# Two-layer fused kernel on one core: attention weights of the scan split ahead of their transposition, the next state ahead of it on TensorE, and changes outside the scan

## The chip, the core and the metric

One Trainium2 chip, one core of it. The metric is the device time of the whole program in microseconds. The kernel before took 1162.68 us (median of 3 runs, 1162.34 to 1164.6). The execution that the profiler recorded took 1161.85 us, and its span from first to last instruction is 1160.1 us.

## The reference, cut to what matters

The input `x` has 64 samples of 64 tokens of 128 channels. Four sublayers follow, each on a layer-normalised `x` and added back to it.

```
x = x + scan_rnn(LN(x), cond, ctx)        # attention in a recurrence over 64 steps
x = x + moe16(LN(x))                      # 16 experts, top 2, capacity 8 a sample
x = x + slot_attention(cond, ctx, LN(x))  # 3 iterations
x = x + moe8(LN(x))                       # 8 experts, top 2, dense

def step(h, x):                           # scan_rnn, each sample
    aw      = softmax(concat(x, h) @ W_attn.T + b_attn)       # 64 weights
    applied = aw @ enc                                        # 64 x 128
    comb    = relu(concat(x, applied) @ W_comb.T + b_comb)
    h_new   = tanh(comb @ W_ih.T + b_ih + h @ W_hh.T + b_hh)
    out     = h_new @ W_out.T + b_out     # kept at 0 once mean(x) == 0 was seen
```

In moe16 a token goes to its two best experts, at the place that its rank among the sample's tokens of that expert gives; ranks of 8 and more are dropped. The result is gathered back with the two gate probabilities.

## The kernel before, in words

The 4096 tokens lie in 32 tiles of 128 partitions, in 8 groups of 4 tiles. Every engine runs its own hand-ordered list of instructions and waits on counting semaphores. `own(...)` issues an instruction and waits for it, `own.do(...)` doesn't wait, `after(eng, name, k)` waits until the step `name` has been done for group k, `prime(eng, name)` first drains the engine and then gives the credits that let the others start. `phase_end` is a meeting of all engines.

The stages, by their place in the profiled span (us):

- 0 to 55.5, preparation. DVE normalises `x`, PE turns it, ACT keeps the turned tiles in two forms (L1583 in fp16, L1584 in fp32), DVE computes the low fp16 part (`low_x`, L1465). A bound on the context (`ctxmax`, one reduction over 128x4096, L1489) scales the weights; then PE folds the context with `W_comb` (`fold`, L1662 and L1667), ACT and DVE split the result in two fp16 parts. Eight groups of logits of `x` follow (L1688), with the router's folded weights computed between them (L1694 to L1702).
- 55.5 to 418, the scan. The 64 samples are two groups of 32, a and b, which take turns: one call of `pair(a, ta_, b, tb_, ...)` on each engine finishes a step of a, starts the next one of a, and does the attention of b. The loop has 63 turns of two calls.
- 418 to 464.9, the output of the scan: for each group of tiles PE computes the output and the first router logits together (`hidden_out`, L999 to L1004), ACT copies the logits, DVE adds the output to X and takes its statistics, POOL makes the roots (L464 to L467) and combines the logits (L477 to L482).
- 464.9 to 485, routing. 485 to 502.5, dispatch: DVE builds one-hot places tile by tile (L607, L612), PE gathers with them (L1046), ACT keeps the result. 502.5 to 536, the 16 experts. 536 to 563, collection: PE turns the one-hot weights (L1088) that DVE builds (L661 to L664), three groups of them ahead of time (`AHEAD`).
- 563 to 859, slot attention. 859 to the end, moe8 (L1208, L1201), which PE can start once ACT and DVE have primed `ffn_silu` and `prod`.

In a call of `pair` before, the order on PE is: the transposition of b's weights (L1722, fp32, by a product with `odd_even`), the hidden state of a (L1727 on the high part of `comb`, L1730 on the low part), the logits of a from x (L1734) and from h (L1736, behind the tanh), the attention of b (32 products, L1712), `W_hh` (L1744) and `W_cx` (L1750). ACT computes exp (L1628), the normalised weights in fp32 (L1631), and three tanh (L1635 to L1638). DVE computes the reciprocal of the sum (L1532), the combination in two parts (L1535 to L1538), the two fp16 parts of the turned weights (L1542 and L1543), for 32 steps a mask of a tile (L1545), the maximum (L1549) and the low part of h (L1553).

Of the kernel before, what the change touches and what calls it, by code (L numbers as in the profile page):

```python
# [32 lines left out]
P = 128  # L33
# [66 lines left out]
def program(nc, d, out):  # L100
    ctx = ExitStack()
    with ctx:
# [8 lines left out]
        def sem(name):  # L111
# [21 lines left out]
               for i in range(2)]  # L133
# [40 lines left out]
        odd_even = sb("odd_even", [BG, 2, BG])  # L174
# [20 lines left out]
        ctxmax, scol, b_cs = (sb(n, [P, 1]) for n in ("ctxmax", "scol", "b_cs"))  # L195
# [9 lines left out]
        weight, nmax, esum, rsum = (  # L205
            [sb(f"{n}{g}", [BG] + more) for g in range(2)] for n, more in (
                ("weight", [NS]), ("nmax", [1]), ("esum", [1]), ("rsum", [1])))
# [27 lines left out]
        WoX, b_outX = (ring[3][1][:, i * EX:(i + 1) * EX] for i in range(2))  # L235
# [9 lines left out]
        (m1, m2, i1, i2, sd1, sd2, sc1, sc2, ra, rb, rc, rd) = (rt[:, i, :] for i in range(12))  # L245
# [52 lines left out]
        ahead = R7[:, 0:AHEAD * 512]  # L298
# [173 lines left out]
        def pool_rest(pool, own):  # L472
            prime(pool, "a_rstd")
            def first_logits(n, u):
                js = slice(n * TPG, (n + 1) * TPG)
                pool.wait_ge(S("logits_kept"), 2 + n + 1)
# [3 lines left out]
                ln_rstd(pool, own, "a", 0, n, n, u)  # L480
# [4 lines left out]
            phase_end(pool, 4)  # L485
            phase_end(pool, 5)
# [16 lines left out]
            after(pool, "weights_turned", AHEAD - 1)  # L503
# [58 lines left out]
        def dve_rest(dve, own):  # L562
# [3 lines left out]
            def add_output(n, u):  # L566
                after(dve, "y", n)
                after(dve, "logits_kept", n)
                for q in range(TPG):
                    j = n * TPG + q  # L570
                    own.do(stt(one(X, j), bank[2 * u + q // 2][:, q % 2 * EX:q % 2 * EX + C], keep[:, ds(j, 1)], one(X, j),
                               ALU.mult, ALU.add))
                own.sync_apart()
                ln_stats(dve, own, "a", 0, n, n, u, X)
# [12 lines left out]
            for k, (oh, i, sd, sc) in enumerate(((oh1, i1, sd1, sc1), (oh2, i2, sd2, sc2))):  # L587
# [7 lines left out]
                own(stt(sc, i, float(CAP), rc, ALU.mult, ALU.add))  # L595
                own(tsc(sc, sc, 100.0 * CAP, None, ALU.add))
                own(stt(sd, sc, 1.0, rb, ALU.add, ALU.mult))
                own(tsc(sd, sd, -1.0, None, ALU.add))
# [3 lines left out]

            def places(n, u):
                after(dve, "dispatched", n - 2)
                for q in range(TPG):
                    j = n * TPG + q
                    own.do(tsc(ring[2][u][:, q * C:(q + 1) * C], iota[:], sd1[:, ds(j, 1)], None, ALU.is_equal))  # L607
                own.sync()
                for q in range(TPG):
                    j = n * TPG + q  # L610
                    cs = slice(q * C, (q + 1) * C)
                    last = stt(ring[1][u][:, cs], iota[:], sd2[:, ds(j, 1)], ring[2][u][:, cs], ALU.is_equal, ALU.add)  # L612
                last.then_inc(S("places"), 1)

            in_order((places, 0))
            phase_end(dve, 5)

# [8 lines left out]

            dve.wait_ge(s_ctxk, 16)
            ctx_stats(0)
            ctx_stats(1)
            for p in range(E0 // 2):  # L630
# [8 lines left out]
                for j in range(2 * p, min(2 * p + 2, AHEAD * TPG)):  # L639
                    cs, ws = slice(j % TPG * C, (j % TPG + 1) * C), slice(j * C, (j + 1) * C)  # L640
                    own.do(tsc(ahead[:, ws], iota[:], sc1[:, j:j + 1], m1[:, j:j + 1], ALU.is_equal, ALU.mult))
                    own.do(tsc(ring[2][0][:, cs], iota[:], sc2[:, j:j + 1], m2[:, j:j + 1], ALU.is_equal, ALU.mult))
                    if j % TPG == TPG - 1:
                        ws = slice(j // TPG * 512, (j // TPG + 1) * 512)
                        own.sync()
                        tt(ahead[:, ws], ahead[:, ws], ring[2][0][:], ALU.add)
# [8 lines left out]
            def weights(n, u):  # L655
                if n >= AHEAD + 2:
                    after(dve, "weights_turned", n - 2)
                for q in range(TPG):
                    j = n * TPG + q
                    cs = slice(q * C, (q + 1) * C)  # L660
                    own.do(tsc(ring[0][u][:, cs], iota[:], sc1[:, ds(j, 1)], m1[:, ds(j, 1)], ALU.is_equal, ALU.mult))  # L661
                    own.do(tsc(ring[1][u][:, cs], iota[:], sc2[:, ds(j, 1)], m2[:, ds(j, 1)], ALU.is_equal, ALU.mult))
                own.sync()
                tt(ring[0][u][:], ring[0][u][:], ring[1][u][:], ALU.add).then_inc(S("weights"), 1)  # L664
# [57 lines left out]
            def attn(k, n, u):  # L722
                done(dve, "attn_exp", k)
                own(dve.reciprocal(tb4[u][:], sm[u][:]))
                for q in range(TPG):
                    cs = slice(q * NS, (q + 1) * NS)
                    last = tsc(ring[4][u][:, cs], ring[4][u][:, cs], tb4[u][:, q:q + 1], EPS_ATTN,  # L727
                               ALU.mult, ALU.add)
                last.then_inc(S("attn"), 1)
# [33 lines left out]
            def f_logits(k, n, u):  # L763
# [5 lines left out]
                     (affine, 6, "M"), (attn, 6, "A"), (update, 7, "A"), (add_mlp, 4, "M"))  # L769
            after(dve, "f_logits_kept", NG - 1)  # L770
# [11 lines left out]
            prime(dve, "y_added")  # L782
            prime(dve, "prod", lead=2 * FC)
# [27 lines left out]
        def act_rest(act, own):  # L811
            prime(act, "a_z", "logits_kept")
# [624 lines left out]
        def _(dve):  # L1437
# [78 lines left out]
            for n in range(NG):  # L1516
                ew_low(n)
                if n + 2 < NG:
                    low_x(n + 2)
# [289 lines left out]
```

## Time and profile before

| | us |
|---|---|
| median of 3 runs | 1162.68 |
| the profiled execution | 1161.85 |
| its span | 1160.1 |
| PE busy | 956.2 (82%) |
| weight loads busy | 754.2 (65%) |
| DVE busy | 774.4 (67%) |
| ACT busy | 566.4 (49%) |
| POOL busy | 504.9 (44%) |

PE, PEld, DVE, ACT and POOL are TensorE's products, its weight loads, VectorE, ScalarE and GpSimd. The busy shares are means over stages that are limited by different things. The mean granted TensorE clock over the span is 0.752 of full speed; it has two levels, 0.5 and 1.0 (1.2 and 2.4 GHz). Of the chain that ended last, 30% of the span is PE, 16% DVE and 7% POOL.

### The profile page before, as it was taken

The numbers are of one execution on the slowest core, as the hardware profiler recorded it, in microseconds if no ns is written. First come the engines' busy times: TensorE is split into PE (matmuls) and PEld (weight loads), VectorE is DVE, ScalarE is ACT, GpSimd is POOL, SyncE is SP. The second block draws the span as 40 slices with busy tenths as digits, with TensorE's granted clock in tenths as the row PEclk, the third lists the DMA queues.
The fourth block names the chain that finished last, engine by engine and source line by source line (L and its number), as shares of the span: only waits on it lengthen the run. The fifth ranks groups of instructions, "written<-read, shape, count | busy, mean of one in ns | idle before, by whom it ended". The sixth has DMA issues, their size and how long they took to land.

```text
span 1160.1 us, 33506 instructions
## 1 busy us (share of the span) xinstructions
PE 956.2 (82%) x10789; PEld 754.2 (65%) x10789; DVE 774.4 (67%) x3165; ACT 566.4 (49%) x1787; POOL 504.9 (44%) x1033
## 2 busy tenths in 40 slices
PE   2899999999999997677817667567569999999998
PEld 1777777777777775424605445454458888888887
DVE  7755555565555544887799989899945555555555
ACT  2444444444444434256568888788652222222222
POOL 3198777777775315022385665847940000000000
PEclk9955555555555555698968878878659999999999
DMA  5000000000000010204000000000000000000000
GB/s 190 1 1 0 0 0 0 0 0 0 0 0 0 0 55 1 73 1 181 2 1 2 1 1 2 1 2 1 1 1 2 9 9 9 9 0 9 9 9 9
DMA packets 3880, 17.17 MB, mean 15 GB/s; under 512 B 1008, under 2 KB 1136, under 8 KB 3056
## 3 DMA queue, kind: packets, MB, share of 16 engines
q1 hardware_dynamic: 3824, 16.52, 3.7%
q8 instruction: 23, 0.38, 0.1%
q14 instruction: 33, 0.27, 0.1%
HBM read 14.42 MB, written 2.10 MB: 14 GB/s over the span
## 4 chain that ended last, share of the span: by engine, by line
PE 30%; DVE 16%; POOL 7%; issue 3%; ACT 3%; ACTq 0%; DVEq 0%; POOLq 0%; PEldq 0%
PE bank L1208 15%; PE bank L1201 10%; DVE bn L453 3%; DVE R L739 2%; POOL rs L466 2%; POOL rs L517 1%; DVE mv L457 1%; DVE ring L727 1%; POOL ring L526 1%; DVE ring L612 1%; DVE R L746 1%; POOL nm L464 1%; POOL ve L465 1%; DVE attn_top L716 1%; PE bank L1062 1%
## 5 line engine op out<-in xcount | busy, mean ns | idle before, releaser
L984 ACT ACTIVATE ring<-bank 128x512 f32<-128x512 f32 x128 | 76.5, 598 | 217.0 <-PE bank L1208 210.5
L1208 PE MATMUL bank<-zT_high_,weights_halves 128*128 x512 | 165.6, 405 | 6.5 <-DVEq L320 3.3
L803 DVE TENSOR_TENSOR ring<-ring,bank 128x512 f32<-128x512 f32 x128 | 88.1, 688 | 68.3 <-PE bank L1208 47.5
L1712 PEld LDWEIGHTS bank<-awb,W1B 128*128 128x128 f16 x4096 | 119.0, 104 | 22.2 <-issue 21.5
L1712 PE MATMUL bank<-awb,W1B 128*128 128x4 f16 x4096 | 129.6, 167 | 0.4 <-DVE awb L1543 0.4
L1201 PEld LDWEIGHTS bank<-W1B,ring 128*128 128x128 f32 x1024 | 123.1, 192 | 4.6
L1201 PE MATMUL bank<-W1B,ring 128*128 128x128 f32 x1024 | 123.4, 275 | 0.0
L791 DVE SCALAR_TENSOR_TENSOR X<-bank,R,X 128x128 f32 x256 | 72.1, 345 | 65.0 <-PE bank L1201 65.0
L1208 PEld LDWEIGHTS bank<-zT_high_,weights_halves 128*128 128x128 f32 x512 | 93.1, 191 | 24.0 <-issue 7.2
L1208 PE MATMUL bank<-zT_low,weights_halves 128*128 x256 | 101.0, 394 | 0.0
L1635 ACT ACTIVATE h<-bank,b_h 128x32 f32<-128x32 f32 x128 | 36.7, 287 | 111.3 <-PE bank L1730 111.3
L1549 DVE TENSOR_REDUCE nmax<-bank 32x1 f32<-32x64 f32 x128 | 27.2, 212 | 71.9 <-PE bank L1736 71.9
L517 POOL TENSOR_TENSOR rs<-ve,mhalf 128x4 f32<-128x4 f32 x64 | 72.1, 1127 | 5.3
L1172 PE MATMUL bank<-wsq,ring 128*128 128x128 f32 x192 | 34.2, 332 | 43.6 <-ACT ring L955 43.6
L1722 PE MATMUL bank<-odd_even,weight 32*64 32x32 f32 x512 | 54.0, 292 | 19.1 <-ACT weight L1631 2.0
L1128 PE MATMUL bank<-ident,ring 128*128 128x128 f32 x224 | 45.6, 340 | 27.1 <-ACT ring L932 24.6
L1128 PEld LDWEIGHTS bank<-ident,ring 128*128 128x128 f32 x224 | 33.5, 176 | 46.9 <-ACT ring L932 26.4
L1722 PEld LDWEIGHTS bank<-odd_even,weight 32*64 32x64 f32 x512 | 40.6, 199 | 35.8 <-issue 34.0
L932 ACT ACTIVATE ring<-R,rs 128x128 f32<-128x128 f32 x192 | 61.3, 402 | 2.5 <-POOL rs L517 2.4
L453 DVE BATCH_NORM_STATS2 bn<-R 128x6 f32<-128x128 f32 x288 | 61.9, 278 | 0.8
L1172 PEld LDWEIGHTS bank<-wsq,ring 128*128 128x128 f32 x192 | 28.8, 230 | 49.2 <-ACT ring L955 48.7
L1628 ACT ACTIVATE bank<-bank,nmax 32x64 f32<-32x64 f32 x128 | 34.3, 268 | 48.5 <-DVE nmax L1549 48.5
(395 smaller groups left out, 2307.2 us busy)
## 6 DMA issues: line engine op xcount, KB each, us to landing
X<-x_dram SPq DMA_DIRECT2D x4, 512.0 KB, 5.7
R<-ctxT_dram SPq DMA_DIRECT2D x1, 2048.0 KB, 12.5
R<-ctx_tok_dram SPq DMA_DIRECT2D x1, 2048.0 KB, 7.7
R<-condb_dram SPq DMA_DIRECT2D x1, 2048.0 KB, 7.9
W1B<-wgu_dram SPq DMA_DIRECT2D x1, 2048.0 KB, 13.2
out_dram<-X SPq DMA_DIRECT2D x8, 256.0 KB, 2.0
W1B<-wgf_dram SPq DMA_DIRECT2D x1, 1024.0 KB, 4.6
W1B<-wdn_dram SPq DMA_DIRECT2D x1, 1024.0 KB, 15.2
```

The lines of the kernel that those rows point to most:

```text
L453: own.do(dve.bn_stats(bn6[w][u][:, q], one(src, n * TPG + q)))
L517: root = pool.tensor_tensor(rs[0][u][:], ve[0][u][:], mhalf[:], ALU.pow)
L791: own.do(stt(one(X, j), bank[6 + e % 2][:, q * C:(q + 1) * C], one(cw, j)[:, e:e + 1], one(X, j), ALU.mult, ALU.add))
L803: tt(ring[2 + f][e % 2][:], ring[f][e % 2][:], bank[2 + f][:], ALU.mult).then_inc(S("prod"), 1)
L932: last = act.activation(dst, src, ACT.Copy, scale=rs[0][u][:, q:q + 1])
L984: act.activation(ring[f][e % 2][:], bank[f][:], ACT.Silu).then_inc(S("ffn_silu"), 1)
L1128: last = pe.transpose(bank[u][:, q * C:(q + 1) * C], src, ident[:])
L1172: last = mm(bank[4 + u][:, q * C:(q + 1) * C], ring[2][u][:, q * C:(q + 1) * C], W["w2"], start=True, stop=True)
L1201: last = mm(bank[6 + e % 2][:, q * C:(q + 1) * C], ring[2 + f][e % 2][:, q * C:(q + 1) * C], wdn[:, e * FC + f, :], start=(f == 0), stop=( ...
L1208: last = mm(ps, wgu2[w_][:, e, at:at + P], zT2[z_][:, ds(n * 512, 512)], start=(i == 0), stop=(i == 2))
L1712: last = mm(psC[g][:, 4 * p:4 * p + 4], EWp[i][:, g * (BG // 2) + p, :], awb[g][:, 2 * p:2 * p + 2, :].rearrange("p b k -> p (b k)"), star ...
L1722: last = mm(psT[b][i * NS:(i + 1) * NS], weight[b][:], odd_even[:, i], start=True, stop=True)
```

## The change

In the scan:

- ACT writes the high part of the normalised weights in fp16 (`w16[b][:, 0]`); DVE then computes the low part from PSUM (`w16[b][:, 1]`). PE transposes both parts with four fp16 products instead of two in fp32, and DVE copies both with one cast to `awb`.
- On PE the logits from x and the hidden state of a come first, then `W_cx`, then the transposition of b's weights, then the logits from h and the attention.

Outside it:

- Preparation: the bound on the context is a sum of magnitudes that ACT makes in two halves (`sum_ctx`); `low_x` moves from DVE to POOL; the router's folded weights are computed ahead of the folds.
- Output: PE first computes all 8 groups of outputs in 8 banks, then the router logits of each group, once DVE has added that group's output. POOL makes the roots ahead of its wait for the logits.
- Routing and places: one-hot places of 8 a tile (`place`, `kept`), and whole groups of 128x512 as products of one-hots (`crossed`). One product a group is made by DVE, one by POOL (`second_places`), and DVE adds them.
- Experts and collection: the weights by `crossed` too; the one-hots are scaled once. The memset of V's ones waits for the last turned weights.
- Slot attention: scaling and epsilon as two instructions over 128x256 instead of four over 128x64.
- Moe8: ACT and DVE prime `ffn_silu`, `y_added` and `prod` ahead of their routing.

```diff
@@ scan, ACT
-                    act.activation(weight[b][:], psE[b], ACT.Copy, scale=rsum[b][:])\
-                        .then_inc(S(f"weights_ready{b}"), 1)
+                    act.activation(w16[b][:, 0], psE[b], ACT.Copy, scale=rsum[b][:])\
+                        .then_inc(S(f"weights_high{b}"), 1)
@@ scan, DVE, behind the low part of comb
                 if b is not None:
+                    dve.wait_ge(S(f"weights_high{b}"), tb_ + 1)
+                    stt(w16[b][:, 1], psE[b], rsum[b][:], w16[b][:, 0], ALU.mult, ALU.subtract)\
+                        .then_inc(S(f"weights_low{b}"), 1)
                     dve.wait_ge(S(f"turned{b}"), tb_ + 1)
-                    own(dve.tensor_copy(awb[b][:, :, 0], psT[b]))
-                    tt(awb[b][:, :, 1], psT[b], awb[b][:, :, 0], ALU.subtract).then_inc(S(f"placed{b}"), 1)
+                    dve.tensor_copy(awb[b][:], psT[b].rearrange("p (k b) -> p b k", k=2)).then_inc(S(f"placed{b}"), 1)
@@ scan, PE
             def pair(a, ta_, b, tb_, end, begin):
-                if b is not None:
-                    wait_apart(pe, S(f"weights_ready{b}"), tb_ + 1)
-                    for i in range(2):
-                        last = mm(psT[b][i * NS:(i + 1) * NS], weight[b][:], odd_even[:, i], start=True, stop=True)
-                    last.then_inc(S(f"turned{b}"), 1)
+                if begin:
+                    mm(psL[a], ident[:, a * BG:(a + 1) * BG], one(XL, ta_), start=True, stop=False)
                 if end:
...
                 if begin:
-                    mm(psL[a], ident[:, a * BG:(a + 1) * BG], one(XL, ta_), start=True, stop=False)
+                    x_t = xh16[:, ds(ta_, 1), a * BG:(a + 1) * BG].rearrange("p t b k -> p (t b k)")
+                    for i in range(2):
+                        mm(psC[a], WP["WcxT"][:, i], x_t, start=(i == 0), stop=False, skip_group_check=True)
+                if b is not None:
+                    wait_apart(pe, S(f"weights_low{b}"), tb_ + 1)
+                    for k in range(2):
+                        for i in range(2):
+                            last = mm(psT[b][i * NS:(i + 1) * NS, k * BG:(k + 1) * BG], w16[b][:, k], odd_even[:, i],
+                                      start=True, stop=True)
+                    last.then_inc(S(f"turned{b}"), 1)
@@ preparation, ACT and DVE
+            def sum_ctx(i):
+                half_ = slice(i * NT * C // 2, (i + 1) * NT * C // 2)
+                act.activation(W1B[:, half_], ctxT[:, half_], ACT.Abs, accum_out=ctx_sum[:, i:i + 1])\
+                    .then_inc(S("ctx_summed"), 1)
-            own(dve.tensor_reduce(ctxmax[:], ctxT, AX_X, ALU.max, apply_absolute_value=True))
-            tsc(mB, mB, ctxmax[:], None, ALU.mult).then_inc(S("dve_prepared"), 1)
+            dve.wait_ge(S("ctx_summed"), 2)
+            tsc(mB, mB, ctx_sum[:, 0:1], ctx_sum[:, 1:2], ALU.mult, ALU.add).then_inc(S("dve_prepared"), 1)
@@ output, PE (for all n first the outputs, then for all n)
+                pe.wait_ge(S("output_added"), n + 1)
+                for b in range(2 * TPG):
+                    q, r = b // 2, b % 2
+                    mm(ps_x[r * NS:(r + 1) * NS, q * E0:(q + 1) * E0], xhT[:, :, n * 8 + b], wr0c, start=True, stop=True)
+                for q in range(TPG):
+                    last = mm(ps_h[:, q * E0:(q + 1) * E0], hidden(n * TPG + q), Wo_router, start=False, stop=True,
+                              skip_group_check=True)
@@ places and weights
+        def crossed(eng, to, picked, places, n):
+            js = slice(n * TPG, (n + 1) * TPG)
+            four = [P, TPG, E0, CAP]
+            return eng.tensor_tensor(to.rearrange("p (q e s) -> p q e s", q=TPG, e=E0),
+                                     picked[:, js].unsqueeze(3).to_broadcast(four),
+                                     places[:, js].unsqueeze(2).to_broadcast(four), ALU.mult)
@@ POOL
+            for n in range(NG):
+                after(pool, "places", n - 2)
+                crossed(pool, ring[2][n % 2][:], oh2, kept2, n).then_inc(S("second_places"), 1)
@@ DVE
+            def first_places(n, u):
+                after(dve, "places", n - 2)
+                own.do(crossed(dve, ring[0][u][:], oh1, kept1, n))
             def places(n, u):
                 after(dve, "dispatched", n - 2)
...
+                dve.wait_ge(S("second_places"), n + 1)
                 own.sync()
...
+                tt(ring[1][u][:], ring[0][u][:], ring[2][u][:], ALU.add).then_inc(S("places"), 1)
...
+            def weights_of(n, to, other):
+                own.do(crossed(dve, to, oh1, place1, n))
+                own(crossed(dve, other, oh2, place2, n))
+                return tt(to, to, other, ALU.add)
```

How PE's list changes in one call of `pair` in the loop (the new file's lines are some 20 higher; `w` is `w16`). Before:

```order
L1722 MATMUL bank<-odd_even,weight 64x32 x2
L1727 MATMUL bank<-comb,WihT_parts 128x32 x3
L1730 MATMUL bank<-comb,WihT_parts 128x32 x2
L1734 MATMUL bank<-R,ident 32x64
L1736 MATMUL bank<-wat,h 32x64
L1712 MATMUL bank<-awb,W1B 128x4 x32
L1744 MATMUL bank<-h,WhhT_parts 128x32 x5
L1750 ISA
L1750 MATMUL bank<-R,WcxT_parts 128x64 x2
```

Now:

```order
L1735 MATMUL bank<-R,ident 32x64
L1739 MATMUL bank<-comb,WihT_parts 128x32 x3
L1742 MATMUL bank<-comb,WihT_parts 128x32 x2
L1748 ISA
L1748 MATMUL bank<-R,WcxT_parts 128x64 x2
L1753 MATMUL bank<-odd_even,w 64x32 x4
L1758 MATMUL bank<-wat,h 32x64
L1727 MATMUL bank<-awb,W1B 128x4 x32
L1766 MATMUL bank<-h,WhhT_parts 128x32 x5
```

The transposition moved from ahead of the hidden state to behind it, and stands between the hidden state and the logits from h.

DVE's list at the places, before (L607 and L612 are one group, of which there are 8):

```order
L607 TENSOR_SCALAR ring<-iota,rt 128x128 [waits dispatched]
L607 TENSOR_SCALAR ring<-iota,rt 128x128 x3
L612 SCALAR_TENSOR_TENSOR ring<-iota,rt,ring 128x128 [waits dve_own]
L612 SCALAR_TENSOR_TENSOR ring<-iota,rt,ring 128x128 x3
L607 TENSOR_SCALAR ring<-iota,rt 128x128 [waits dispatched]
```

Now (L307 is `crossed`):

```order
L307 TENSOR_TENSOR ring<-R 128x512 [waits places]
L624 TENSOR_TENSOR ring<-ring 128x512 [waits dve_own,second_places,dispatched]
L307 TENSOR_TENSOR ring<-R 128x512 [waits places]
L624 TENSOR_TENSOR ring<-ring 128x512 [waits dve_own,second_places,dispatched]
L307 TENSOR_TENSOR ring<-R 128x512 [waits places]
```

Eight instructions a group became two on DVE, and one of 128x512 on POOL, for which the addition waits.

## Rows read from the trace of the kernel before

**Rows 1.** Windows: busy us (count) of each engine, granted clock, DMA share, GB/s.

```profile
0.00:55.50 55.50, 31.04 (x247) 25.30 (x247) 45.18 (x155) 16.69 (x36) 11.35 (x31) 1.00 0.27 100
...
112.00:295.00 183.00, 172.28 (x3373) 130.88 (x3373) 108.80 (x550) 88.79 (x389) 135.32 (x334) 0.50 0.00 0
...
418.00:464.80 46.80, 38.05 (x222) 28.72 (x218) 19.95 (x101) 18.25 (x70) 22.52 (x64) 0.50 0.09 35
...
485.00:502.50 17.50, 11.17 (x128) 9.54 (x128) 13.59 (x57) 9.76 (x17) 0.00 (x0) 0.87 0.01 1
```

**Rows 2.** Timeline of one call of pair: start, us, engine, line, operation, [idle before].

```profile
412.04 1.01 PE L1712 MATMUL bank<-awb,W1B 128*128 128x4 f16 x32
...
413.01 0.30 ACT L1631 ACTIVATE weight<-bank,rsum 32x64 f32<-32x64 f32 x1 [0.22 <-DVE rsum L1532]
...
413.46 0.42 PE L1722 MATMUL bank<-odd_even,weight 32*64 32x32 f32 x4
413.59 0.19 DVE L1538 SCALAR_TENSOR_TENSOR comb<-bank,comb 128x32 f16<-128x32 f32 x1
...
413.92 0.20 DVE L1542 CAST awb<-bank 128x32 f16<-128x32 f32 x1
413.92 0.21 PE L1730 MATMUL bank<-comb,WihT_parts 128*128 128x32 f16 x2
...
414.17 0.29 ACT L1635 ACTIVATE h<-bank,b_h 128x32 f32<-128x32 f32 x1 [0.86 <-PE bank L1730]
...
414.51 0.42 PE L1736 MATMUL bank<-wat,h 128*32 128x64 f32 x2
...
414.87 1.01 PE L1712 MATMUL bank<-awb,W1B 128*128 128x4 f16 x32
```

**Rows 3.** Timeline of the last calls of pair, where no transposition precedes L1730.

```profile
417.15 1.02 PE L1712 MATMUL bank<-awb,W1B 128*128 128x4 f16 x32 [0.25 <-DVE awb L1543]
...
418.94 0.24 PE L1730 MATMUL bank<-comb,WihT_parts 128*128 128x32 f16 x2
...
419.21 0.29 ACT L1635 ACTIVATE h<-bank,b_h 128x32 f32<-128x32 f32 x1 [1.61 <-PE bank L1730]
```

**Rows 4.** Timeline of the preparation: a copy by ACT, the bound by DVE.

```profile
19.56 0.60 ACT L1584 ACTIVATE R<-bank 128x512 f32<-128x512 f32 x1
...
21.99 4.42 DVE L1489 TENSOR_REDUCE ctxmax<-R 128x1 f32<-128x4096 f32 x1
```

**Rows 5.** Timeline: POOL's first and last instruction on one group of outputs.

```profile
455.91 0.23 POOL L464 TENSOR_SCALAR nm<-mv 128x4 f32<-128x4 f32 x1 [1.40 <-DVE mv L457]
...
458.80 0.32 POOL L479 TENSOR_TENSOR R<-R 128x64 f32<-128x64 f32 x1
```

**Rows 6.** Timeline of the dispatch on PE.

```profile
485.08 4.04 PE L1046 MATMUL bank<-ring,R 64*128 64x128 f32 x32 [5.34 <-DVE ring L612]
...
491.27 1.16 PE L1046 MATMUL bank<-ring,R 64*128 64x128 f32 x16 [0.65 <-DVE ring L612]
```

**Rows 7.** Timeline of the places on DVE, one group.

```profile
493.09 0.87 DVE L607 TENSOR_SCALAR ring<-iota,rt 128x128 f32<-128x128 f32 x4
...
494.00 1.14 DVE L612 SCALAR_TENSOR_TENSOR ring<-iota,rt,ring 128x128 f32<-128x128 f32 x4
```

**Rows 8.** Timeline: two-input instructions of DVE and POOL, alone and side by side.

```profile
558.14 0.69 DVE L664 TENSOR_TENSOR ring<-ring 128x512 f32<-128x512 f32 x1
...
831.69 1.26 POOL L534 TENSOR_TENSOR zT_low<-ring 128x512 fp32r<-128x512 f32 x1
831.71 1.79 DVE L755 TENSOR_TENSOR R<-ring,rows 128x512 f32<-128x512 f32 x1
```

**Rows 9.** Waits in 531 to 563 us: waiter, what it waited for, us, times, longest.

```profile
PE bank L1088 <- DVE ring L664: 3.5, 3, 2.3
```

**Rows 10.** Timeline: the first products of moe8 on PE.

```profile
859.51 1.22 PE L1208 MATMUL bank<-zT_high_,weights_halves 128*128 x2 [3.16 <-ACTq L320]
...
864.47 1.19 PE L1208 MATMUL bank<-zT_high_,weights_halves 128*128 x2 [3.31 <-DVEq L320]
```

More of the change, by code:

```diff
@@ L638, in dve_rest @@
                     ctx_stats(p + 2)
[L639 to L646, printed above, removed]
+                if p % 2 and p // 2 < AHEAD:
+                    weights_of(p // 2, ahead[p // 2], ring[2][0][:])
                 dve.wait_ge(S("down"), 2 * p + 1)
@@ L657, in weights @@
                     after(dve, "weights_turned", n - 2)
[L658 to L664, printed above, removed]
+                weights_of(n, ring[0][u][:], ring[1][u][:]).then_inc(S("weights"), 1)
             def add_collected(n, u):
@@ L724, in attn @@
                 own(dve.reciprocal(tb4[u][:], sm[u][:]))
[L725 to L729, printed above, removed]
+                e4 = ring[4][u][:, 0:TPG * NS]
+                own(tt(e4.rearrange("p (q s) -> p q s", s=NS), e4.rearrange("p (q s) -> p q s", s=NS), bc(tb4[u][:], NS),
+                       ALU.mult))
+                tsc(e4, e4, EPS_ATTN, None, ALU.add).then_inc(S("attn"), 1)
             def update(k, n, u):
@@ L1007, in pe_rest, with hidden @@
-            in_order((hidden_out, 0))
+            def hidden(j):
+                return HT[:, 2 * j:2 * j + 2, :].rearrange("p b t -> p (b t)")
+            for n in range(NG):
+                mm(bank[n][:], ones3[:], bout3[0:3, 0:C].unsqueeze(1).to_broadcast([3, TPG, C]), start=True, stop=False,
+                   skip_group_check=True)
+                for q in range(TPG):
+                    last = mm(bank[n][:, q * C:(q + 1) * C], hidden(n * TPG + q), W["WoT"], start=False, stop=True,
+                              skip_group_check=True)
+                last.then_inc(S("y"), 1)
@@ L1304, in _, with low_x @@
             pool.tensor_scalar(centre[:], ident[:], -1.0 / C, None, ALU.add).then_inc(S("centre"), 1)
+            def low_x(n):
+                pool.wait_ge(S("xh_kept"), n + 1)
+                hi, lo = (xh16[:, :, n * 8:(n + 1) * 8, k] for k in range(2))
+                own.do(pool.tensor_tensor(lo, xhT[:, :, n * 8:(n + 1) * 8], hi, ALU.subtract))
             pool.wait_ge(s_wsq, 16)
@@ L1307, in _ @@
                 if scaled:
+                    for n in range(5):
+                        low_x(n)
                     pool.wait_ge(S("dve_prepared"), scaled)
@@ L1313, in _ @@
                 own(pool.tensor_tensor(part[:, 2], pr, part[:, 1], ALU.subtract))
+            for n in range(5, NG):
+                low_x(n)
+            own.sync()
             pool.nop().then_inc(S("pool_prepared"), 1)
```

159 lines of the change are left out of this document (67 added, 92 removed).

## The prediction

> **What bounds the kernel now.** I read the table of windows first, since the busy shares of the page are means over unlike stages [rows 1]. The scan is a chain of small steps at half clock: in 112 to 295 us PE is busy 94% of the time and the clock stays at 0.50, so "busy" there means latency, not streaming. The output stage is PE's too: 38.05 of 46.80 us, again at 0.50. In the dispatch DVE is the busiest engine, 13.59 of 17.50 us, with PE at 11.17. The preparation has DVE busy 45.18 of 55.50 us. Then I read the timeline of one call of `pair` [rows 2]. One call runs from one attention (412.04) to the next (414.87), 2.83 us. Two chains meet in it. One goes through the weights of b: ACT ends L1631 at 413.31, PE turns at 413.46, and L1730, queued behind, starts at 413.92. The other goes from the end of the attention through `comb`, whose low part ends at 413.78. So L1730 comes 0.14 us behind its input, of which part is the usual signal: in the last call, where nothing is queued ahead, L1730 comes 1.79 us after its attention began [rows 3], against 1.88 here. The transposition sits on the path by some 0.09 us a call, and no more.
>
> **The scan.** Without a transposition ahead of the hidden state, a call is: 1.79 from the attention's start to L1730 and 0.27 to the tanh [rows 3], 0.34 from tanh to the logits (414.17 to 414.51), 0.36 to the next attention (to 414.87) [rows 2]. Sum 2.76. What is moved ahead must not eat this: the logits from x run while PE waits for `comb`; `W_cx` and the transposition run while ACT does the tanh. Next late is the new wait of b's weights, now a path of its own: low part of `comb` ends at 1.74 (413.78 less 412.04), DVE's low weights about 0.3 (nearest: L1538's 0.19 over half as many elements), a signal of 0.1 to PE, four fp16 products and their latency 0.3 (from 413.46 to the cast at 413.92 the fp32 ones take 0.46), one cast 0.23 (now 0.20 for half the elements) and 0.06 to PE. That is 1.74 + 0.3 + 0.1 + 0.3 + 0.23 + 0.06 = 2.73: just below 2.76, so hidden, but with 0.03 us to spare. Both bounds: with 0.19 and 0.20 taken as they are it would be 2.59; with everything at its dearest (0.36, 0.15, 0.46, 0.29, 0.06) it is 3.06. ACT's high weights were there long before. Queued behind the waiting DVE instruction are the mask and the maximum of a, which come after the logits anyway. A call costs 2.76 instead of 2.83; over 126 calls that is 8.8 us, and I take 8.5 for the thin margin.
>
> **Preparation.** DVE loses 4.42 us of L1489 [rows 4], but ACT's sums take its place: a 128x512 copy is 0.60, so a half of 2048 elements is at most 2.4 and, if a fixed part is paid once, about 2. The first of them stands ahead of a root that DVE needs, and costs DVE about 1.7 of waiting. `low_x` on POOL takes SBUF from DVE (below) for some 1.3 in the chain. The router's fold leaves the end of the stage, about 1 us of PE, and reappears where PE idles. I take −2 (0 to −3.5).
>
> **Output.** PE's work hardly shrinks at equal clock: 8 groups of outputs, then 8 of logits, with more weight loads. What changes is who ends. POOL needs from 455.91 to 459.12, 3.2 us a group [rows 5], and its roots of group n+1 stand behind the logits of group n, so after the first logits the stage ends 8 groups later: 26 us with ACT's tail. Before, the stage took 44.6 (420.3 to 464.9, the window of rows 1 less its head). When the first logits come hangs on the clock. In the dispatch PE ran products of 128 columns back to back, 32 instructions in 4.04 us, 0.126 each; later ones took 0.073 [rows 6]: the clock had gone from 1.2 to 2.4 GHz. The outputs are now 8 groups of such products in a row, without a wait. A group is eight instructions of 128 columns that pass twice (fp32) and one of 512 columns; at the two levels of the clock that is 2.1 and 1.1 us, an estimate, taken as 2.2 and 1.2. Two groups at the lower level, six at the upper, and one group of logits: the first logits are there after 14 us, 40 in all, −4.4. At the lower level throughout they come after 21: 47, or +2.6. For that speaks that the stage before stayed at 0.50 with PE at work for 38.05 of 46.80 us [rows 1]; its products were the same size, but small ones and gaps stood between. I take −4.4, since the dispatch is nearer to what is now there. The Trainium skill, "TensorE: Matmul & The Clock Gate", Part 1, says that the clock is throttled by default and that sustained activity releases it; by that rule the outputs run at 2.4 GHz, but the old stage should have too, and its row says 0.50.
>
> **Places.** Before, a group is 0.87 + 1.14 on DVE, 1.96 from group to group [rows 7]. Now DVE has two instructions of 0.69, and POOL one of 1.26. Side by side that would be 1.4 a group. But the trace has two such instructions side by side [rows 8]: POOL's ran from 831.69 to 832.95, and DVE's, issued at 831.71, took 1.79 instead of 0.69, ending 0.55 after POOL's. They take turns. So a group costs 2 x 0.69 + 1.26 = 2.64, and 8 groups 5.4 us more than before; the dispatch (1.16) and ACT hide behind it. I take +5.2. The Trainium skill, "GPSIMD Engine Reference", Key points, says that POOL shares its SBUF interfaces with DVE's instructions of two SBUF inputs; the trace agrees, with 1.79 against 0.69. Bounds: −3 (PE's first two groups at half clock keep it from 8 x 0.5) and +6.5.
>
> **Experts, collection, the rest.** In the experts the scaled one-hots add 2 x 0.69 and each of three groups saves about 0.4 (eight at 0.22 plus 0.69, against three of 0.69): 0 within 1. In the collection PE waited 3.5 us for DVE's weights [rows 9]; a group on DVE falls from 2.45 to 2.1 and the memset and the first addition of POOL leave the way: −3.4. Slot attention: 4 x 0.22 against one of about 0.42 and one of about 0.35: 0. Moe8: PE stood 3.16 for ACT's prime and 3.31 for DVE's [rows 10]; both primes now come ahead of the routing. PE then runs four products and waits for the first `prod`, which still comes behind DVE's routing: of 6.5 I take 3.8 (2.5 to 4.5).
>
> **Sum** against the profiled execution: −8.5 −2 −4.4 +5.2 −3.4 −3.8 = −16.9, 1161.85 − 16.9 = 1144.95. It stands 0.83 below the median of the runs shown, so 1146.
>
> **Rivals.**
> - *The places run side by side.* For it: DVE and POOL use different buffers. Against: [rows 8]. Then −3 instead of +5.2: 1138.
> - *The clock stays low in the output.* For it: it stayed so for the whole stage before [rows 1]. Against: [rows 6]. +2.6 instead of −4.4: 1153.
> - *The scan gains nothing:* the b path comes out at 2.83, 0.1 above my sum, which is as much as the uncertainty of one of its five terms. 1154.5.
> - *Slower: the b path decides the scan.* DVE, PE, DVE, PE pass b's weights one after another, all behind `comb`. The point is 2.83 us; at its dearest, 3.06, it costs 0.23 x 126 = 29 us instead of gaining 8.5, which the other edits (−8.4) don't pay: 1183. From 2.90 on the kernel is not faster.
> - *More than said:* the clock rises in parts of the scan or of slot attention (mean 0.752 over the span): 1130.
>
> **How the numbers follow.** The forecast holds with 0.50, places side by side 0.12, clock low 0.12, scan without gain 0.14, b path 0.06, more 0.06. Its own range is 1140 to 1151. Leaving out the slower rival and the fastest, and with the bounds of places and preparation, the range is 1135 to 1157. A measurement of this kernel tells 0.2%, 2.3 us, from no change: faster 0.92, same 0.03 (a b path near 2.90), slower 0.05.
>
> **What would show it.** Right: calls of `pair` 2.76 apart, the tanh about 0.07 earlier after its attention, the awb cast ending just ahead of the logits' end; in the places DVE instructions longer than 0.69 or late, and 2.6 a group; a granted clock of 1.0 within the outputs; PE starting moe8 some 3 us after the last router product at most. Wrong: PE's attention waiting on the awb cast in every call (b path), a places stage shorter than before, an output stage at 0.50 throughout.

## The result and the profile after

The changed kernel takes 1158.13 us (median of 5 runs, 1153.86 to 1158.22) against 1163.60 (1162.34 to 1165.01) on the same chip: a ratio of 0.9935, 95% interval 0.9917 to 0.9953. It is faster, by 5.5 us where 17 were forecast, and outside the range of 1135 to 1157. Timed again with another ten runs it gave 1159.85 (1157.99 to 1162.46), ratio 0.9962 (0.9949 to 0.9975).

The scan first, since half of the forecast hung on it. This is the timeline of the changed kernel over one call of `pair` (start, us, engine, line, operation, idle before), to be read against [rows 2]; L1739 and L1742 are PE's high and low products of `comb`, L1753 the transposition, L1758 the logits, L1727 the attention.

```profile
320.60 1.02 PE L1727 MATMUL bank<-awb,W1B 128*128 128x4 f16 x32
...
321.92 0.19 DVE L1544 TENSOR_SCALAR comb<-bank 128x32 f16<-128x32 f32 x1
322.15 0.19 DVE L1546 SCALAR_TENSOR_TENSOR comb<-bank,comb 128x32 f16<-128x32 f32 x1
322.23 0.16 PEld L1739 LDWEIGHTS bank<-comb,WihT_parts 128*128 128x128 bf16 x3 [0.35 <-issue]
322.46 0.14 PEld L1742 LDWEIGHTS bank<-comb,WihT_parts 128*128 128x128 bf16 x2
322.49 0.21 PE L1742 MATMUL bank<-comb,WihT_parts 128*128 128x32 f16 x2
322.74 0.29 ACT L1653 ACTIVATE h<-bank,b_h 128x32 f32<-128x32 f32 x1 [0.87 <-PE bank L1742]
322.82 0.28 PE L1753 MATMUL bank<-odd_even,w 32*64 32x32 f16 x4
323.08 0.42 PE L1758 MATMUL bank<-wat,h 128*32 128x64 f32 x2
323.15 0.22 DVE L1553 CAST awb<-bank 128x64 f16<-128x64 f32 x1 [0.63 <-PE bank L1753]
323.44 0.32 PE L1727 MATMUL bank<-awb,W1B 128*128 128x4 f16 x6
```

The call still takes 2.84 us (320.60 to 323.44), and L1742 still comes 1.89 after its attention, though no transposition is ahead of it. Look at the gaps ahead of PE's weight loads (PEld): the high part of `comb` ends at 322.11 and L1739's load starts 0.12 later, the low part ends at 322.34 and L1742's load starts at 322.46, again 0.12. In the last call of the same trace, outside the loop, the same two steps are 0.06 and 0.05:

```profile
418.01 0.19 DVE L1544 TENSOR_SCALAR comb<-bank 128x32 f16<-128x32 f32 x1
418.24 0.19 DVE L1546 SCALAR_TENSOR_TENSOR comb<-bank,comb 128x32 f16<-128x32 f32 x1
418.26 0.15 PEld L1739 LDWEIGHTS bank<-comb,WihT_parts 128*128 128x128 bf16 x3 [0.64 <-DVE comb L1544]
...
418.48 0.13 PEld L1742 LDWEIGHTS bank<-comb,WihT_parts 128*128 128x128 bf16 x2
```

The code is the same and the operands are the same. What differs is the wait: `wait_apart` with a constant ends up on the product itself, and with the loop's register it is an instruction of its own, ahead of the product, with a wait for a constant semaphore that `wait_apart` puts in front of it there. Whether this is the cause, the experiments below test.

The kernel before has the same difference. From the end of its L1538 to L1730 it takes 0.14 in [rows 2] (413.78 to 413.92). In its last call L1538 is

```profile
418.69 0.19 DVE L1538 SCALAR_TENSOR_TENSOR comb<-bank,comb 128x32 f16<-128x32 f32 x1
```

and ends at 418.88, 0.06 ahead of L1730 [rows 3].

The output, by windows of the changed kernel (busy us and count of each engine, granted clock, DMA share, GB/s), to set beside the third of [rows 1]: before, all of it stood at 0.50.

```profile
419.50:423.80 4.30, 4.26 (x15) 3.16 (x16) 1.46 (x6) 0.00 (x0) 0.00 (x0) 0.50 0.70 252
423.80:437.40 13.60, 13.60 (x109) 11.23 (x107) 7.32 (x39) 1.88 (x6) 3.17 (x10) 1.00 0.09 37
437.40:460.80 23.40, 19.71 (x152) 18.79 (x151) 9.56 (x52) 14.30 (x44) 19.40 (x55) 0.50 0.01 2
```

The clock rises 4.3 us into the eight groups of outputs (0.50 is 1.2 GHz, 1.00 is 2.4) and falls again in the router products. The Trainium skill, "TensorE: Matmul & The Clock Gate", Part 1, has sustained activity release the clock; in this stage the trace agrees, with the rise 4.3 us in, and in the scan it doesn't, with PE busy for 172.28 of 183.00 us at 0.50 [rows 1].

The places, in a timeline to set beside [rows 7, 8] (L307 is `crossed`, L624 the addition, L1053 the dispatch):

```profile
482.55 0.69 DVE L307 TENSOR_TENSOR ring<-R 128x512 f32<-128x512 f32 x1
482.59 1.58 POOL L307 TENSOR_TENSOR ring<-R 128x512 f32<-128x512 f32 x1 [0.62 <-DVE ring L624]
483.37 1.34 DVE L624 TENSOR_TENSOR ring<-ring 128x512 f32<-128x512 f32 x1
...
491.38 1.16 PE L1053 MATMUL bank<-ring,R 64*128 64x128 f32 x16 [1.04 <-DVE ring L624]
```

POOL's instruction ends at 484.17, 0.93 after DVE's first is over (483.24), and DVE's addition ends 0.54 after POOL's: they take turns, 2.20 us a group. The Trainium skill, "GPSIMD Engine Reference", Key points, states contention between POOL and those DVE instructions that read two SBUF inputs; the trace agrees, with 1.34 for an addition that takes 0.69 alone [rows 8].

The next table has the length of each stage, against the profiled execution of before. A stage lasts to the end of its last instruction: the scan to DVE's last on `tok`, the output to ACT's last normalised tile, the dispatch to PE's last gathering product, the experts to DVE's copy, the collection to ACT's last copy of turned weights, slot attention to DVE's last copy of router logits. Times are us; the last two columns are runs of the experiments below, put here so that each term is read once:

| stage (length before) | forecast | changed, 1153.86 us | changed, second profile | both comb waits on the product |
|---|---|---|---|---|
| preparation, to the first attention (58.7) | −2 | −2.2 | −1.0 | −0.1 |
| scan (361.2) | −8.5 | +1.8 | +1.6 | −7.8 |
| output (44.3) | −4.4 | −3.2 | +0.5 | −1.0 |
| routing and dispatch (36.2) | +5.2 | +2.7 | +3.3 | +1.2 |
| experts (35.6) | 0 | −0.1 | −0.6 | −0.5 |
| collection (24.3) | −3.4 | −3.6 | −3.0 | −3.1 |
| slot attention (296.4) | 0 | +1.1 | +0.8 | +0.6 |
| moe8 (303.5) | −3.8 | −4.4 | −1.5 | −2.9 |
| sum | −16.9 | −8.0 | 0.0 | −13.5 |

The profile that came with the result is the fastest of its runs; the other four were some 4 us longer. A reader who takes the column of −8.0 for the kernel credits the output and moe8 with too much.

### The profile page after: what moved, and what is told of

It reads as the page before. It is cut to its first block, busy times and chain, and to the rows that moved or that the text cites. A ratio compares the mean times of both kernels' runs of the same rounds, so it can differ in the third digit from the quotient of the medians.

```text
span 1152.1 us, 33296 instructions
## 1 busy us (share of the span) xinstructions
PE 966.8 (84%) x10853; PEld 765.9 (66%) x10853; DVE 759.2 (66%) x3010; ACT 570.4 (50%) x1774; POOL 533.3 (46%) x1049
## 4 chain that ended last, share of the span: by engine, by line
PE 64%; DVE 18%; POOL 8%; issue 6%; ACT 3%; DMA 1%; ACTq 0%; SPq 0%; DVEq 0%; POOLq 0%
PE bank L1215 15%; PE bank L1727 11%; PE bank L1208 10%; PE bank L1758 4%; PE bank L1735 4%; DVE bn L464 3%; PE bank L1739 3%; PE bank L1753 2%; DVE R L744 2%; PE bank L1742 2%; POOL rs L477 2%; PE bank L1748 2%; PE bank L1766 2%; POOL rs L531 1%; DVE mv L468 1%
## 5 line engine op out<-in xcount | busy, mean ns | idle before, releaser
L1727 PEld LDWEIGHTS bank<-awb,W1B 128*128 128x128 f16 x4096 | 119.4, 105 | 22.7 <-DVE awb L1553 22.7
L1727 PE MATMUL bank<-awb,W1B 128*128 128x4 f16 x4096 | 130.0, 167 | 0.3 <-DVE awb L1553 0.3
L1208 PEld LDWEIGHTS bank<-W1B,ring 128*128 128x128 f32 x1024 | 122.9, 191 | 4.4
L1208 PE MATMUL bank<-W1B,ring 128*128 128x128 f32 x1024 | 123.2, 275 | 0.0
L1553 DVE CAST awb<-bank 128x64 f16<-128x64 f32 x128 | 28.7, 224 | 80.7 <-PE bank L1753 80.7
L1179 PE MATMUL bank<-wsq,ring 128*128 128x128 f32 x192 | 34.9, 337 | 37.7 <-ACT ring L958 37.7
L1215 PEld LDWEIGHTS bank<-zT_low,weights_halves 128*128 128x128 f32 x256 | 48.5, 189 | 10.3
L1735 PE MATMUL bank<-R,ident 128*32 (+1 forms) x256 | 53.8, 314 | 1.6 <-DVEq L293 1.2
## 6 DMA issues: line engine op xcount, KB each, us to landing
W1B<-wgu_dram SPq DMA_DIRECT2D x1, 2048.0 KB, 13.2
```

The lines of the kernel that those rows point to most:

```text
L1179: last = mm(bank[4 + u][:, q * C:(q + 1) * C], ring[2][u][:, q * C:(q + 1) * C], W["w2"], start=True, stop=True)
L1208: last = mm(bank[6 + e % 2][:, q * C:(q + 1) * C], ring[2 + f][e % 2][:, q * C:(q + 1) * C], wdn[:, e * FC + f, :], start=(f == 0), stop=( ...
L1215: last = mm(ps, wgu2[w_][:, e, at:at + P], zT2[z_][:, ds(n * 512, 512)], start=(i == 0), stop=(i == 2))
L1727: last = mm(psC[g][:, 4 * p:4 * p + 4], EWp[i][:, g * (BG // 2) + p, :], awb[g][:, 2 * p:2 * p + 2, :].rearrange("p b k -> p (b k)"), star ...
L1735: mm(psL[a], ident[:, a * BG:(a + 1) * BG], one(XL, ta_), start=True, stop=False)
```

## Experiments

**The changed kernel again.**

> The changed kernel once more, to see where its executions differ: one took 1153.9, four 1157 to 1158, as far apart as the whole gain. Theory clock: the difference lies in a stage where PE's granted clock flips between 0.50 and 1.0 (slot attention or the output), so a profile at 1158 shows the scan's calls unchanged at 2.83 us and one of the other stages about 4 us longer with a lower clock. Rival: all stages stretch a little, by 0.4%, the scan by 1.5 us.

Measured: 1159.85 us, the profiled execution with a span of 1160.1. The scan's calls are 2.83 as before. What differs from the first profile is the clock in three places. In the output:

```profile
420.50:433.10 12.60, 12.56 (x45) 9.40 (x45) 9.06 (x44) 0.00 (x0) 1.69 (x4) 0.50 0.33 126
433.10:439.90 6.80, 6.80 (x55) 5.59 (x54) 0.00 (x0) 0.00 (x0) 0.00 (x0) 1.00 0.00 0
439.90:465.20 25.30, 22.79 (x175) 21.76 (x175) 9.56 (x52) 15.90 (x49) 20.85 (x60) 0.50 0.01 2
```

The rise comes 12.6 us in, not 4.3, with the same instructions ahead of it, and the stage lasts 44.7 us, not 41.0. At the start of moe8 PE's products of `zT_low` drop from 0.63 to 0.39 us each by 857.4 in the first profile and stay there; here they drop by 863.5, are back at 0.63 in 868 to 871, and the stage is 2.9 us longer. In the preparation eight of PE's fold products (L1680) take 2.08 us at first; the first eight to take 1.06 start at 35.72 in the first profile and at 38.78 here, and the stage is 1.2 us longer. So the theory of the clock holds, in three stages instead of one. The change brings the output stage among those whose length depends on when the clock rises.

**PE's comb waits on the product.**

```
-                    wait_apart(pe, S(f"comb_ready{a}"), ta_ * 2 - 1)
+                    pe.wait_ge(S(f"comb_ready{a}"), ta_ * 2 - 1)
...
-                    wait_apart(pe, S(f"comb_ready{a}"), ta_ * 2)
+                    pe.wait_ge(S(f"comb_ready{a}"), ta_ * 2)
```

> PE's two waits for comb stand on the product itself and not in an instruction ahead of it. Theory wait: inside the loop PE starts 0.12 us after DVE's comb part has ended, in the peeled last call 0.05; the wait against a register in an instruction of its own costs 0.07, and it is on the path in every call. Then a call falls from 2.83 to 2.77 and the kernel by 7 to 8 us. Rival b path: the awb cast, which ends 0.05 us before the attention starts, holds it; a call stays at 2.83, the kernel within 1 us, and L1742 alone comes 0.07 earlier.

Measured: 1148.46 us (1146.46 to 1148.91), ratio to before 0.9861 (0.9844 to 0.9878), 11.4 us below the changed kernel on the same chip. A call takes 2.76 us. The timeline of this kernel, the same place in a call:

```profile
318.41 1.01 PE L1727 MATMUL bank<-awb,W1B 128*128 128x4 f16 x32
...
319.95 0.19 DVE L1546 SCALAR_TENSOR_TENSOR comb<-bank,comb 128x32 f16<-128x32 f32 x1
319.97 0.26 PE L1739 MATMUL bank<-comb,WihT_parts 128*128 128x32 f16 x3
320.20 0.24 PE L1742 MATMUL bank<-comb,WihT_parts 128*128 128x32 f16 x2
...
320.47 0.29 ACT L1653 ACTIVATE h<-bank,b_h 128x32 f32<-128x32 f32 x1 [0.79 <-PE bank L1742]
320.81 0.42 PE L1758 MATMUL bank<-wat,h 128*32 128x64 f32 x2
320.84 0.22 DVE L1553 CAST awb<-bank 128x64 f16<-128x64 f32 x1 [0.52 <-PE bank L1753]
321.17 0.48 PE L1727 MATMUL bank<-awb,W1B 128*128 128x4 f16 x12
```

L1742 comes 1.79 after its attention, as in the last call of [rows 3], and the attention follows L1758 by 0.36 as ever. The cast, which ended 0.06 ahead of the attention, moved along with L1742 and holds nothing. The scan is 7.8 us shorter than before and 9.6 shorter than in the first profile of the changed kernel: the forecast's 8.5 is there, behind an edit that the change doesn't make. The rival of the b path falls.

**The same edit in the kernel before.**

> The same edit in the kernel before. Theory wait and queue: there L1727 also stands behind the fp32 transposition, which lets it go at 323.36 at the earliest, so the low products can come at most 0.03 earlier: a call 2.80 to 2.83, the kernel 0 to -4 us. Rival, the transposition is in nobody's way: -7 to -8 us, as in the changed kernel.

Measured: 1163.06 us, ratio 0.9988 (0.9973 to 1.0002); a call 2.82 us instead of 2.83.

```profile
324.50 0.43 PE L1722 MATMUL bank<-odd_even,weight 32*64 32x32 f32 x4
324.63 0.19 DVE L1538 SCALAR_TENSOR_TENSOR comb<-bank,comb 128x32 f16<-128x32 f32 x1
324.86 0.26 PE L1727 MATMUL bank<-comb,WihT_parts 128*128 128x32 f16 x3
324.96 0.21 PE L1730 MATMUL bank<-comb,WihT_parts 128*128 128x32 f16 x2
```

The low part is there at 324.82, but L1730 stands behind L1727, and that behind the transposition until 324.86. So two things held PE to the same 0.01 us in the kernel before: the transposition in the queue and the form of the wait. Taking away either alone gives at most that 0.01 a call; both give 0.07. My rival for this run (the transposition in nobody's way) falls too: it is in the way, and it wasn't the only thing.

**The old scan in the changed kernel.** PE's part of the edit; `weight` in fp32 and the two awb instructions come back with it.

```
-                    wait_apart(pe, S(f"weights_low{b}"), tb_ + 1)
...
+                if b is not None:
+                    wait_apart(pe, S(f"weights_ready{b}"), tb_ + 1)
+                    for i in range(2):
+                        last = mm(psT[b][i * NS:(i + 1) * NS], weight[b][:], odd_even[:, i], start=True, stop=True)
+                    last.then_inc(S(f"turned{b}"), 1)
                 if end:
```

> The changed kernel with the scan of before, so that only the edits outside the scan are in. By the two traces the scan itself became 1.75 us longer: this kernel 1.7 us below the changed one, calls at 2.83. By the prediction the scan had gained 8.5: this one 8.5 us above.

Measured: 1159.26 us, ratio 0.9956 (0.9942 to 0.9971), the same as the changed kernel's 0.9962. In the trace the scan is 361.7 us, 1.1 to 1.3 less than in the changed kernel. The scan edit by itself costs that much there, and nothing that the totals can tell.

**The low part's wait alone.**

```
-                    wait_apart(pe, S(f"comb_ready{a}"), ta_ * 2)
+                    pe.wait_ge(S(f"comb_ready{a}"), ta_ * 2)
```

> The changed kernel with only the second of PE's two comb waits, the one for the low part, put on its product; the first stays an instruction of its own. Theory: only the low part's wait is on the path, since PE has the three high products issued within 0.08 us and then waits anyway; calls at 2.76 us, the kernel 9 to 10 us below the changed one. Rival, each wait apart costs its 0.07 in the path or PE's queue as such is too slow: half the gain or none, 2.80 to 2.83.

Measured: 1148.81 us, ratio 0.9868 (0.9847 to 0.9890), calls of 2.76. The one wait ahead of L1742 is the whole effect.

**Both waits, once more.**

> The changed kernel with both waits on the products, once more: 1148 to 1149 us. By the clock theory its profile has the same calls of 2.76 us, and its output stage lasts 39 us plus 0.45 times the time from the scan's end to the rise of the clock.

Measured: 1147.42 us, ratio 0.9860 (0.9840 to 0.9880), calls of 2.76. In its profile the rise comes 12.6 us after the scan's end; 39 + 0.45 x 12.6 = 44.7, and the stage lasts 44.8.

The runs from here on start from the kernel with both comb waits on the product, called the base: 0.9861 and 0.9860 of the time before. The sets of runs were timed on different chips, so ratios are compared; with their intervals, two of them tell some 3 us (0.0027).

**Two casts for awb**, one behind the other.

```
-                    dve.tensor_copy(awb[b][:], psT[b].rearrange("p (k b) -> p b k", k=2)).then_inc(S(f"placed{b}"), 1)
+                    dve.tensor_copy(awb[b][:, :, 0], psT[b][:, 0:BG])
+                    dve.tensor_copy(awb[b][:, :, 1], psT[b][:, BG:2 * BG]).then_inc(S(f"placed{b}"), 1)
```

> On the same base, the awb cast of 0.22 us is made in two, one behind the other. It prices the path through b's weights: the cast ends at 321.06, PE's attention starts at 321.16 and can follow by 0.05. Theory, a margin of 0.05: two casts take 0.1 to 0.15 longer, a call 0.05 to 0.10, the kernel +6 to +12 us. Rival, the path through b has 0.1 or more to spare: 0 to +2 us.

Measured: 1150.70 us, ratio 0.9902 (0.9881 to 0.9923); a call 2.787 us in the median, 0.027 more than the base's; the scan is 2.5 us longer than in the profile of the base in the same set, and the kernel 3.3 above it. Lines behind this edit are one higher in this kernel.

```profile
320.12 0.24 PE L1743 MATMUL bank<-comb,WihT_parts 128*128 128x32 f16 x2
...
320.88 0.18 DVE L1554 CAST awb<-bank 128x32 f16<-128x32 f32 x1
...
321.12 1.01 PE L1728 MATMUL bank<-awb,W1B 128*128 128x4 f16 x32
```

The casts end 0.94 after L1743, where one ended 0.86 after L1742: 0.08 longer, of which 0.05 was to spare. It lies between what I gave the two theories, because I had the second cast at 0.1 to 0.15. The path of the prediction's slower rival exists, and was 0.05 us away from deciding the scan.

**The places on DVE alone** (POOL's loop out, its product behind DVE's first).

```
-            for n in range(NG):
-                after(pool, "places", n - 2)
-                crossed(pool, ring[2][n % 2][:], oh2, kept2, n).then_inc(S("second_places"), 1)
...
                 own.do(crossed(dve, ring[0][u][:], oh1, kept1, n))
+                own.do(crossed(dve, ring[2][u][:], oh2, kept2, n))
```

> On the kernel with PE's comb waits on the products: in the dispatch POOL's products of one-hots and places go to DVE. Theory turns: DVE and POOL never run these at once (now 2.20 us a group: 0.69, POOL 0.93, 0.54), so DVE alone with 3 x 0.69 and three gaps takes 2.1 to 2.2 a group, and the stage is within 1 us of what it is with POOL. Rival, they run at least partly side by side: DVE alone is 0.5 us a group dearer, +4.

Measured: 1148.86 us, ratio 0.9874 (0.9855 to 0.9892), the base being 0.9861. Its DVE:

```profile
475.73 1.29 DVE L307 TENSOR_TENSOR ring<-R 128x512 f32<-128x512 f32 x2
477.13 0.69 DVE L621 TENSOR_TENSOR ring<-ring 128x512 f32<-128x512 f32 x1
477.86 1.29 DVE L307 TENSOR_TENSOR ring<-R 128x512 f32<-128x512 f32 x2
```

2.13 us a group alone, 2.20 with POOL. A second engine on instructions of this kind is worth nothing here that the total can tell.

**The places of before** in the dispatch, tile by tile on DVE.

```
-            in_order((first_places, 0), (places, 1))
+                    own.do(tsc(ring[2][u][:, q * C:(q + 1) * C], iota[:], sd1[:, ds(j, 1)], None, ALU.is_equal))
...
+                    last = stt(ring[1][u][:, cs], iota[:], sd2[:, ds(j, 1)], ring[2][u][:, cs], ALU.is_equal, ALU.add)
+            in_order((places, 0))
```

> The same base with the dispatch's one-hots of before, tile by tile on DVE alone (the weights of the collection stay crossed). Theory, by the two traces: 1.96 instead of 2.20 us a group and the first product of the dispatch 1.5 us sooner, against six more small routing instructions of 0.2 in place of two of 0.43: -2 to -3 us. Rival, PE at the lower clock sets the pace of the dispatch: within 0.5 us.

Measured: 1148.85 us, ratio 0.9869 (0.9849 to 0.9890), no difference from the base. The stretch from the output's end to the dispatch's is 36.6 us instead of 37.3 to 39.5, as before's 36.2, but the experts behind it took 36.3, where the others have 34.9 to 35.7. The total is as the rival had it, but it can't exclude −2 us, and the mechanism isn't the rival's: 0.7 to 2.9 us are saved in the trace of the stage. At the end they are not there. The experts took back 0.6 to 1.4, and moe8 took 302.1 us, where 299.1 to 302.1 occur in the profiles with the same code there; whether anything else did stays open.

**The primes behind the routing again.**

```
-            prime(dve, "y_added")
-            prime(dve, "prod", lead=2 * FC)
             after(dve, "f_logits_kept", NG - 1)
...
             after(dve, "zT_kept", NG - 1)
+            prime(dve, "y_added")
+            prime(dve, "prod", lead=2 * FC)
```

ACT's `prime` of `ffn_silu` goes back in the same way.

> The same base with the primes of the last expert stage behind the routing again, as before the change. Theory, primes worth what PE waited for: ACT's and DVE's primes hold PE's first products up by 2 x 3.2 us, of which 3.8 come back: +3 to +4 us. Rival, the clock takes it: in the profiles the stage gained 4.4, 1.5 and 2.9 us, with the granted clock at 0.50 for longer where it gained less; then +1 to +2 us.

Measured: 1148.72 us, ratio 0.9878 (0.9857 to 0.9898). In the trace, from the end of slot attention to PE's first product of the down projection (L1208; L1201 in the kernel before), it is 14.65 us again, as before the change (14.65), where ten of the eleven other profiles with early primes have 12.6 to 13.2 (the first 11.3, with an early rise of the clock). So the primes are worth 1.5 to 2 us up to there, as the clock theory had it. The whole stage lasts 302.5 us, against 300.5 to 302.1 in those ten, and the total, 0.0017 above the base, can't tell so little, and wouldn't exclude +4 us either. Why not the 3.8: the second wait of [rows 10] has another behind it, DVE's first product, which comes after the routing. In the changed kernel:

```profile
858.74 0.39 PE L1215 MATMUL bank<-zT_low,weights_halves 128*128 x1
862.22 0.70 PE L1215 MATMUL bank<-zT_high_,weights_halves 128*128 x2 [3.09 <-DVE ring L808]
```

**The attention weights of the slots tile by tile.**

```
-                tsc(e4, e4, EPS_ATTN, None, ALU.add).then_inc(S("attn"), 1)
...
+                for q in range(TPG):
+                    cs = slice(q * NS, (q + 1) * NS)
+                    last = tsc(ring[4][u][:, cs], ring[4][u][:, cs], tb4[u][:, q:q + 1], EPS_ATTN,
+                               ALU.mult, ALU.add)
```

> The same base with the attention weights of the slots scaled tile by tile again (4 x 0.25 us, in place of 0.43 and 0.29). In the profile of the change the slot attention was 1.15 us longer than before. Theory form: the second of the two large instructions waits for the first, 24 times 0.05 us: -1.2 us and visible from the first of them on. Rival clock: the same length within 0.5 us, the difference came with PE's granted clock.

Measured: 1149.80 us, ratio 0.9882 (0.9860 to 0.9903), so nothing in the total; the stage lasts 296.8 us against 297.0 to 297.7 in the others and 296.1 to 296.4 before. Some half of the difference may be the form; the rest stays open.

**Router products between the outputs.**

```
-            for n in range(NG):
+            def out_y(n, u):
...
-            for n in range(NG):
+            def out_router(n, u):
...
+            in_order((out_y, 0), (out_router, 2))
```

> On the same base, PE runs the router products of a group two groups behind its outputs, not after all eight. Theory dense: the rise of the clock in the output comes from the outputs' products of 128 columns in a row; mixed with the small router products it stays at 0.50 as in the kernel before, a group costs PE 2.5 + 3.3 us, the stage 46 to 48 us against 43.2: +3 to +4 us. Rival, the order matters little, POOL's 3.2 us a group start earlier: 40 us, -3 us.

Measured: 1153.53 us, ratio 0.9908 (0.9890 to 0.9927), 5 to 6 us above the base.

```profile
411.00:460.00 49.00, 46.42 (x272) 39.96 (x272) 19.02 (x96) 15.45 (x50) 22.73 (x64) 0.50 0.10 33
```

The clock doesn't rise in this one profile, and the stage lasts 48.9 us, with PE busy for 46.42 of 49.00. In the eleven profiles with the outputs' eight groups in a row it rose each time, after 4.4 to 12.7 us. Theory dense holds, and the order inside the stage is worth 4 to 8 us.

## Why the prediction was wrong

- **What bounds the kernel.** The reading of the scan as a chain through `comb` was right. The step that failed is "the transposition sits on the path by some 0.09 us a call, and no more". I took the last call of [rows 3] as a call without a transposition. It is also one outside the loop, and that difference was the one that counted: 0.12 against 0.05 from DVE's end to PE's weight load. The comparison changed two things, and I named one. In the trace of before the same step was there to read, 0.14 in [rows 2] and 0.06 in that last call. The runs showed in its place that the transposition and the wait apart each held L1730 to the same moment: moved away alone, the transposition gives nothing (calls of 2.83), and with the wait on the product as well, 0.07.
- **The scan's sum.** 1.79 + 0.27 + 0.34 + 0.36 = 2.76 was right for the path as soon as the wait is on the product: 2.76 measured in each profile with that edit alone. With the wait left as it was, 2.83. This one term, −8.5 against +1.7, is 10 of the 12 us missed. Why the new scan with its old waits is 1.1 to 1.3 us longer than the old one stays open.
- **The b path.** 2.73 of 2.76, 0.03 to spare: measured 0.05. My rival "the scan gains nothing" (chance 0.14, 1154.5) has the right result and the wrong mechanism; the awb cast ended 0.06 before the attention in every call, which looks like its cause and was shown not to be.
- **Preparation.** −2 forecast, −2.2, −1.0 and −0.1 measured; the stage moves with the point where PE's products get faster. The kernel before with new waits, same code there, took 2.2 us more than before. In the traces the first record of a granted clock of 1.0 lies at 34.7, 37.1 and 39.1 us in the three profiles of the table, at 35.7 before and at 40.6 in the kernel before with new waits (ahead of that record the view of windows prints 1.00 too, as in [rows 1]). An estimate with the output's 0.45 us for each us of delay: without this part, the preparation has 42.6 us in both profiles of the old code and 40.8 to 41.1 in all twelve of the new. So the edits gave some −1.6, and the moment of the rise moved the stage by up to 2.6 us.
- **Output.** The mechanism held: in the first profile the clock rose within the outputs, at the second group. In nine of eleven profiles of this order it rose later, 6.8 to 12.7 us after the scan's end. The stage lasts 39 us plus 0.45 times that delay in all eleven, so −3.2 is the best case, −1 the usual one (9.5), and nothing when it comes at 12.6. I had forecast the rise with one moment, where it needed a spread of 4 us. My estimate of a group, 2.2 and 1.2 us at the two levels, was low too: 2.55 and 1.41 (419.54 to 422.09, 425.65 to 427.05).
- **Places.** The turns held, the rival "side by side" falls. The term was mis-sized: I took POOL's 1.26 of [rows 8] whole, of which 0.93 excludes DVE, so a group is 2.20 and not 2.64. Routing and dispatch are +1.2 to +3.3 in the table instead of +5.2, and the first product of the dispatch, 1.1 to 1.7 us later, is about half of it or more.
- **Collection, experts.** −3.0 to −3.6 against −3.4, −0.1 to −0.6 against 0: as forecast. **Slot attention** +0.8 to +1.1 instead of 0, mostly unexplained.
- **Moe8.** 3.8 forecast. The primes gave 1.5 to 2 up to the first down projection, because the wait behind them, for DVE's first product, comes after the routing anyway; the rest up to 4.4 was an early rise of the clock in the one profile, an account that no run tested by itself.

The best kernel of the study is the changed one with its comb waits on the product: 1148.46 and 1147.42 us in two sets, ratio 0.986 to before.

## What to carry to other kernels

When one call of a loop is faster than the others, list everything that differs in it, the form of its waits and addresses too, before naming the work that is absent. In a chain of steps of 0.2 us, read the time from each signal to the start of what it releases: 0.12 at one place and 0.05 at another is a finding. Where two causes hold an instruction to the same moment, an edit that removes one shows nothing; try both together before it is called worthless. And where the clock's rise comes at a varying moment, one profile is one draw: forecast with a spread and take a second profile before stages are compared.

## What the runs showed of the hardware

- After a wait that PE makes in an instruction of its own, against a register, its next weight load started 0.12 us after the producer ended; on the product, against a register too (the hidden state's at L1758, or L1742 in the experiment), 0.04 to 0.06. It was not tried whether the instruction or the second, constant wait that goes with it costs the 0.07.
- DVE's and POOL's products of two SBUF inputs (128x512, fp32) never overlapped: 2.20 us with POOL, 2.13 with DVE alone.
- The granted clock rose 4.4 to 12.7 us after the scan's end in eleven profiles with the same products ahead, and not at all in the one with small products between. Together with the moment of the rise in the preparation and in moe8, this goes with 7.8 of the 8.0 us between two profiled executions of one kernel.
